# Attention and feed-forward on eight cores: four buffers for the score maxima, the down weights loaded behind them, transposes one product later, masks of two key blocks by one product

## The chip, the cores and the metric

The kernel runs on all eight NeuronCores of one Trainium2 chip, as one program on each. Each core has a matrix engine (TensorE, PE in the profile), VectorE (DVE), ScalarE (ACT), GpSimd (POOL) and SyncE (SP), which here issues every DMA. The metric is the device time of the slowest core, in microseconds (us). Cores 2b and 2b + 1 share batch b: one takes the even queries, the other the odd ones, so no core waits for another.

## The reference

A transformer layer with a causal attention and a gated feed-forward part, each with a residual and a layer norm behind it. What matters here is the attention:

```python
qkv = (x @ w_qkv).reshape(b, s, 3, HEADS, HEAD_DIM)      # b=4, s=1024, 512 wide, 16 heads of 32
scores = einsum('bqhd,bkhd->bhqk', q / sqrt(HEAD_DIM), k)
scores = where(causal_mask, scores, -1e10)
attn = softmax(scores)
out = einsum('bhqk,bkhd->bqhd', attn, v).reshape(b, s, HIDDEN) @ w_out
x = layernorm(x + out)
# feed-forward: Hadamard transform, W_up and W_gate, silu * up, Hadamard transform, W_down
x = layernorm(x + ffn(x))
```

## The kernel before

Each core has 512 queries (four tiles of 128) and 1024 keys of its batch. First come the projections: q and k are split into a high and a low part, kept in stacks of 96 rows (`q_stacks`, `k_stacks`) over four heads each, and v is kept as `v_all`. The pairs of heads 0 to 3 are put into the stacks straight from what the projections left; the pairs 4 to 7 come later from DRAM (`load_pair`, L365, transfers q_stacks<-q_parts and k_stacks<-k_parts), into the place of pairs 0 to 3.

**Row products.** The softmax subtracts each query's maximum. The kernel finds it ahead of the scores proper: `row_item` on TensorE (L919) multiplies queries by keys, query on the partition, in five products a head ("row" items r = 0 to 4), and VectorE takes their maxima (L751 masked, L755 plain, L759 joins the halves) into `neg_max`. When a head's five are done, its maxima [128 queries x 4] are transposed by TensorE (L907, a "turn" item) and VectorE copies the [4 x 128] result into `neg_row` (L743). From there SyncE writes it as the 97th row of that head's `q_stacks` (`load_max`, L385, a transfer of 2 KB, q_stacks<-neg_row); the score product then adds it by itself, against a row of ones in `k_stacks`. `neg_row` has two buffers, used in turn by head: the copy of head h waits for the landed row of head h - 2 (semaphore `max_ld`).

**The items' order.** `row_items` writes one list that TensorE and VectorE both walk: the rows of head h, with the turn of head h - 1 behind row 0 of head h, and two of the four inverse items (L910, which spread the reciprocals of the row sums). An item uses one of two PSUM banks in turn, so item n on TensorE waits until VectorE has read item n - 2. The first `BEFORE` items run ahead of the score tiles. Twenty-four of them stand between the value projection's products, one item after each three products (L948). The rest of the list is dealt out over the score tiles, 2.25 a tile (`items_end`).

**Score tiles.** A pair of heads has five tiles, 40 in all, and a tile on TensorE is: the first of its items; `scores(g)`, where up to four products (L973, key on the partition) write the blocks of two heads into two banks; the masks, one bf16 product of the identity and a [128 x 64] mask for each block on the diagonal (L977), added into PSUM; the remaining items; and `times_v(g - 3)`, the products with `v_all` (L991). ScalarE takes the exponential of each tile (L598). The first tile of pair p waits for the rows of heads 2p and 2p + 1.

**SyncE's queue** is one list of issues with waits between, so an issue that waits holds up all those behind it. Around the change it is: two stores of k (L428, 1 MB each), two of the four loads of the down weights (`wd_raw`, L431, 1 MB each), the four rows of heads 0 to 3 (L385), then `wd_raw[3]` (L436), `wo_raw` (L438), and a loop over the tiles with the later rows, `store_o` (L399 and L401), `load_pair`, and the reciprocal rows (L409). GpSimd turns the down weights by butterflies (L499, L504), whose results are read from L525 on in the feed-forward part.

**The inverse.** The sums of four heads reach VectorE by DMA; it takes their reciprocal (`inverse`, L730) at tile `inverse_at(kt)`: 15, 25 and 35 for kt = 0, 1, 2. SyncE sends them on one tile later, and the inverse items of kt = 0 and 1 stand in tiles 19 and 30.

Of the kernel before, what the change touches and what calls it, by code (L numbers as in the profile page):

```python
# [13 lines left out]
P = 128  # L14
# [33 lines left out]
DIAGONALS = [[col for col, _, _ in pieces] for pieces in PIECES]  # L48
# [20 lines left out]
def row_items():  # L69


    items = []
    for h in range(H):
        for r in range(NR):
            items.append(("row", h, r))
            if r == 0 and h > 0:
                items.append(("turn", h - 1, 0))
            if r == 1 and h in (11, 15):
                items.append(("inverse", (h - 11) // 4, 0))
    return items + [("turn", H - 1, 0), ("inverse", 2, 0), ("inverse", 3, 0)]  # L80
# [25 lines left out]
def inverse_at(kt):  # L106

    return last_tile(4 * kt + 3) + LAG + 3
# [50 lines left out]
def build(nc, io):  # L159
# [8 lines left out]
    with ctx:  # L168
# [9 lines left out]
        neg_row = [sb(f"neg_row{s}", [TT, P], F32R) for s in range(2)]  # L178
# [50 lines left out]

        masked_rows = {r: at(f"masked_rows{r}", XR + 23040 + n * BANK, [BANK]) for n, r in enumerate(MASKED_ROWS)}  # L230
# [40 lines left out]
        max_ld = [sem(f"max_ld{s}") for s in range(2)]  # L271
# [69 lines left out]
        with nc.Block() as block:  # L341
            @block.sync
            def _(sp):
# [38 lines left out]
                def load_max(h):  # L382
# [3 lines left out]
                                 words(neg_row[h % 2][:, :])).then_inc(max_ld[h % 2], 16)  # L386
# [43 lines left out]
                for i in range(2):  # L430
                    sp.dma_start(wd_raw[i], io["wd"][i]).then_inc(wd_ld[i], 16)  # L431
                for h in range(PAIRS):
                    load_max(h)
                staged_wait(sp, q_staged[2:] + k_staged[2:])
# [253 lines left out]
            def _(dve):  # L688
# [43 lines left out]
                def row_item(n):  # L732
# [7 lines left out]
                    if kind == "turn":  # L740
                        if h >= 2:
                            dve.wait_ge(max_ld[h % 2], 16 * (h // 2))
                        nc.vector.tensor_copy(neg_row[h % 2][:, :], b[0:TT, 0:P]).then_inc(rows_read, 1)  # L743
                        return
# [130 lines left out]
            def _(pe):  # L875
# [84 lines left out]
                def scores(g):  # L960
                    pair, pos = divmod(g, PER_PAIR)
                    if pos == 0:
                        for one in range(2):
                            pe.wait_ge(max_ld[one], 16 * (pair + 1))
# [10 lines left out]
                    last = {col // BANK: col for col in DIAGONALS[pos]}  # L975
                    for col in DIAGONALS[pos]:
                        mm = nc.tensor.matmul(out[:, col:col + G], eye[:, :], diagonal[:, :], start=False,  # L977
                                              stop=last[col // BANK] == col)
# [200 lines left out]
```

## Time and profile before

| what | us |
|---|---|
| median of 3 runs (lowest, highest) | 349.26 (348.8, 350.82) |
| the profiled execution, as timed | 348.0 |
| its span, the slowest core (7) | 346.2 |
| the other cores' spans | 335.0 to 345.1 |
| TensorE busy on core 7 | 320.2 (92%) |
| VectorE, ScalarE, GpSimd busy | 146.5, 140.4, 173.1 |
| DMA, share of 16 engines, queue of SyncE | 36.8% |

The profile is one execution on core 7, and its span runs from the first to the last instruction of the core. Busy time of TensorE is modelled, since its products overlap: a share of 92% doesn't say that the remaining 8% is all that could be gained. A row of a timeline gives the start, the length, engine, line, operation, output<-input and how many were merged; in brackets stands the idle time of the engine before it and what ended that.

### The profile page before, as it was taken

Reading aid. Unit: us, or ns where it says so; the run is one execution under the profiler, and the core shown is the slowest. Engines: PE = TensorE matmul, PEld = TensorE weight load, DVE = VectorE, ACT = ScalarE, POOL = GpSimd, SP = SyncE. Lnnn points to the kernel's source line nnn. Section 1 sums busy time; section 2 is a strip of 40 time slices with the busy share of each in tenths; the row PEclk is TensorE's granted clock in tenths of the full one; section 3 lists DMA queues with packets and bytes.
Section 4 is the critical chain, followed back from the end, with each engine's and each line's share of the span. In section 5 each row is a group of like instructions: output and inputs, shape, how many; then the busy total and the mean of one; then the engine's idle time right before and its main releaser. Section 6 shows DMA issues by size and latency. Waiting matters only on the chain.

```text
span 346.2 us, 4327 instructions; the slowest of 8 cores (335.0 to 346.2 us)
## 1 busy us (share of the span) xinstructions
PE 320.2 (92%) x1593; PEld 235.5 (68%) x1593; DVE 146.5 (42%) x342; ACT 140.4 (41%) x209; POOL 173.1 (50%) x86
## 2 busy tenths in 40 slices
PE   4799999918999899999999899999999999999993
PEld 1688888806655455555566578888888888888882
DVE  0444417705866568655144623323321123222256
ACT  2234521100554454556873845556542241322210
POOL 4515399902999999990032028868744522000000
PEclk9699999976999999999999999999999999999998
DMA  5978889990644364203133001321312210000002
GB/s 49 269 213 296 293 221 201 265 268 0 241 114 115 85 138 128 43 10 129 51 120 123 2 0 62 116 68 61 123 61 96 88 61 0 0 2 0 1 32 91
DMA packets 14541, 36.64 MB, mean 106 GB/s; under 512 B 3812, under 2 KB 4152, under 8 KB 13496
## 3 DMA queue, kind: packets, MB, share of 16 engines
q1 hardware_dynamic: 14520, 36.36, 36.8%
q8 instruction: 13, 0.21, 0.3%
q14 instruction: 8, 0.07, 0.1%
HBM read 26.80 MB, written 5.24 MB: 93 GB/s over the span
## 4 chain that ended last, share of the span: by engine, by line
PE 80%; DMA 9%; DVE 6%; issue 2%; ACT 2%; SPq 1%; DVEq 0%
PE psum L1084 25%; PE psum L1093 10%; PE psum L991 8%; PE psum L886 7%; PE psum L919 7%; PE psum L948 6%; PE psum L973 5%; DMA q_stacks<-neg_row 4%; PE psum L945 3%; DMA raw<-in_wqkv 3%; PE psum L1051 2%; PE psum L1070 2%; PE psum L910 1%; DMA o_half<-o_out 1%; PE psum L977 1%
## 5 line engine op out<-in xcount | busy, mean ns | idle before, releaser
L1084 PE MATMUL psum<-xt,wug_part 128*128 128x512 f32 x384 | 88.7, 389 | 0.1
L1084 PEld LDWEIGHTS psum<-xt,wug_part 128*128 128x128 f32 x384 | 72.0, 188 | 15.6 <-issue 0.5
L519 POOL TENSOR_TENSOR wug_part<-wug_raw,wug_part 128x1024 fp32r<-128x1024 f32 x16 | 38.4, 2403 | 58.2 <-ACT wug_part L591 58.2
L598 ACT ACTIVATE probs<-psum 128x1024 f32<-128x1024 f32 (+1 forms) x40 | 37.6, 940 | 40.4 <-PE psum L977 40.2
L919 PE MATMUL psum<-k_stacks,q_stacks 96*128 96x512 f32 (+1 forms) x96 | 37.1, 424 | 11.5 <-DVE neg_row L743 8.3
L751 DVE CUSTOM_DVE_ANT_0 masked_rows<-psum,row_mask 128x256 f32<-128x256 f32 (+1 forms) x64 | 34.4, 556 | 21.6 <-PE psum L919 21.1
L1093 PE MATMUL psum<-wd_hi,h_part 128*128 128x512 f32 x128 | 39.6, 389 | 0.0
L991 PE MATMUL psum<-probs,v_all 128*33 128x512 f32 (+7 forms) x256 | 38.4, 413 | 0.0
L849 DVE SCALAR_TENSOR_TENSOR hidden<-psum,ws_ug,silu 128x512 f32<-128x512 f32 x16 | 12.0, 751 | 58.3 <-PE psum L1084 58.3
L919 PEld LDWEIGHTS psum<-k_stacks,q_stacks 96*128 96x128 f32 x96 | 17.8, 195 | 24.6 <-DVE neg_row L743 9.6
L504 POOL TENSOR_TENSOR spare<-wd_raw 128x1024 f32<-128x1024 f32 x12 | 28.6, 2400 | 0.5
L504 POOL TENSOR_TENSOR wd_raw<-spare 128x1024 f32<-128x1024 f32 x12 | 28.1, 2364 | 0.5
L525 POOL TENSOR_TENSOR rot_part<-wd_raw,rot_part 128x512 fp32r<-128x512 f32 x16 | 20.4, 1298 | 15.2 <-ACT rot_part L648 15.2
L948 PE MATMUL psum<-wv_part,x_part 128*128 128x512 f32 x96 | 27.8, 417 | 0.0
L1093 PEld LDWEIGHTS psum<-wd_hi,h_part 128*128 128x128 f32 x128 | 24.0, 188 | 5.0
L666 ACT ACTIVATE silu<-psum,ws_ug 128x512 f32<-128x512 f32 x16 | 11.0, 690 | 37.8 <-PE psum L1084 37.8
L973 PE MATMUL psum<-q_stacks,k_stacks 97*128 97x448 f32 (+7 forms) x128 | 25.9, 314 | 0.0
L499 POOL TENSOR_TENSOR wd_raw<-wd_raw,ws_dp 128x2048 f32<-128x2048 f32 x4 | 18.3, 4577 | 15.1 <-ACT v_all L546 15.1
L755 DVE TENSOR_REDUCE neg_max<-psum 128x1 f32<-128x512 f32 x32 | 21.7, 688 | 9.5 <-PE psum L919 9.5
L973 PEld LDWEIGHTS psum<-q_stacks,k_stacks 97*128 97x128 f32 x128 | 22.0, 189 | 4.4 <-issue 3.0
L1093 PE MATMUL psum<-wd_lo,h_part 128*128 128x512 f32 x64 | 24.9, 389 | 0.0
L991 PEld LDWEIGHTS psum<-probs,v_all 128*33 128x33 f32 x256 | 11.6, 110 | 17.7 <-issue 14.9
(102 smaller groups left out, 409.4 us busy)
## 6 DMA issues: line engine op xcount, KB each, us to landing
wug_raw<-in_wug SPq DMA_DIRECT2D x16, 512.0 KB, 3.3
wd_raw<-in_wd SPq DMA_DIRECT2D x4, 1024.0 KB, 12.2
q_stacks<-q_parts SPq DMA_DIRECT2D x24, 128.0 KB, 3.1
k_stacks<-stage_k SPq DMA_DIRECT2D x24, 128.0 KB, 3.0
k_stacks<-k_parts SPq DMA_DIRECT2D x12, 256.0 KB, 4.4
raw<-in_wqkv SPq DMA_DIRECT2D x8, 256.0 KB, 7.9
q_parts<-stage_q SPq DMA_DIRECT2D x4, 512.0 KB, 9.6
k_parts<-stage_k SPq DMA_DIRECT2D x2, 1024.0 KB, 8.1
```

Of the source, the lines that this page charges most:

```text
L504: nc.gpsimd.tensor_tensor(dst[:, :, col], src[:, :, 0], src[:, :, 1], op).then_inc(bf_done, 1)
L519: nc.gpsimd.tensor_tensor(wug[f % 3][1], wug_raw[f % 2], words(wug[f % 3][0]), ALU.subtract).then_inc(wug_done, 1)
L598: nc.scalar.activation(probs[g % NP][:, 0:n], bank(2 * (g % 2), n), ACT.Exp, scale=SCALE).then_inc(exp_done, 1)
L751: mm = nc.vector.tensor_tensor_reduce(masked_rows[r][:, col:col + w], b[:, col:col + w], row_mask[:, BANK - w:], -1.0, -MASKED, ALU.add, A ...
L755: mm = nc.vector.tensor_reduce(out, b[:, col:col + w], AX.X, ALU.max, negate=True)
L886: mm = nc.tensor.matmul(bank(JOB_BANKS[job]), w_part[w][wp][:, k, m * P:(m + 1) * P], x_part[xp][:, k, :, 0, :], start=(k == 0 and n == 0) ...
L919: mm = nc.tensor.matmul(out[:, col:col + w], q[:, t * P:(t + 1) * P], k[:, k0:k0 + w], start=x == 0, stop=x == len(products) - 1)
L948: mm = nc.tensor.matmul(out, x_part[xp][:, k, m, :, :].rearrange("p o g -> p (o g)"), w_part[2][wp][:, k, :], start=x == 0, stop=x == 11)
L973: nc.tensor.matmul(out[:, col:col + w], ks[s][:, h4, kb * P:(kb + 1) * P], qs[s][:, h4, G * kb:QN], start=col % BANK == 0, stop=False)
L991: mm = nc.tensor.matmul(psum[rows, b + q0:b + QN], v_all[:, kb, 2 * pair + one, :], probs[g % NP][:, col:col + w], start=kb == 0, stop=kb ...
L1084: mm = nc.tensor.matmul(bank(banks[f % 2]), wug[f % 3][wp][:, which, k, :], xt[xp][:, k, :], start=x == 0, stop=x == 11)
L1093: mm = nc.tensor.matmul(bank(DOWN_BANKS[t]), h_part[hp][f % 4][:, t * P:(t + 1) * P], wd[wp][:, :, f, :], start=(f == 0 and n == 0), stop= ...
```

## The change

There are four edits.

1. `neg_row` gets four buffers (and `max_ld` four semaphores), laid in the arena instead of allocated by name. The copy of head h now waits for the row of head h - 4.
2. The loads of `wd_raw[0]` and `wd_raw[1]` move on SyncE's queue from ahead of the row of head 0 to behind the row of head 2.
3. The turn of head h - 1 stands behind row 1 of head h, no longer behind row 0, so `BEFORE` grows from 25 to 26 items and the tiles start one item further on. `inverse_at` gives 16 and 26 for kt = 0 and 1; kt = 2 stays at 35.
4. The masks: where both heads of a tile have a mask at columns `first` and `first + apart` of a bank, one product with the mask broadcast twice and an output in two pieces takes the place of two. A tile of four masks has two products, the last tile of a pair has one, the first keeps its two.

```diff
--- before.py
+++ after.py
@@ -45,7 +45,7 @@
     ((0, 0, 4), (256, 1, 4)),
 )
 
-DIAGONALS = [[col for col, _, _ in pieces] for pieces in PIECES]
+DIAGONALS = (((0, 0), (512, 0)), ((0, 448), (512, 448)), ((0, 384), (512, 384)), ((0, 320), (512, 320)), ((0, 256),))
 WO_FROM = NT - 9
 CLOSING = 4
 WIDTH = (1024, 1024, 1024, 1024, 512)
@@ -73,7 +73,7 @@
     for h in range(H):
         for r in range(NR):
             items.append(("row", h, r))
-            if r == 0 and h > 0:
+            if r == 1 and h > 0:
                 items.append(("turn", h - 1, 0))
             if r == 1 and h in (11, 15):
                 items.append(("inverse", (h - 11) // 4, 0))
@@ -105,7 +105,7 @@
 
 def inverse_at(kt):
 
-    return last_tile(4 * kt + 3) + LAG + 3
+    return last_tile(4 * kt + 3) + LAG + (4 if kt < 2 else 3)
 
 
 
@@ -175,7 +175,6 @@
         had = [sb(f"hadamard{s}", [P, P], F32R) for s in range(2)]
         select = sb("select", [KT, P], F32)
         neg = [sb(f"neg_max{s}", [P, 8], F32) for s in range(2)]
-        neg_row = [sb(f"neg_row{s}", [TT, P], F32R) for s in range(2)]
         su_ug = sb("su_ug", [P, KT], F32)
         su_dp = sb("su_dp", [P, FT], F32)
         ws = sb("ws_ug", [P, 2 * FT], F32)
@@ -227,6 +226,7 @@
         wo = [at(f"wo{s}", STACKS + s * 2048, [KT, D], F32R) for s in range(2)]
         row_mask = at("row_mask", XR + 22528, [BANK])
 
+        neg_row = [at(f"neg_row{s}", XR + 16384 + s * P, [P], F32R, TT) for s in range(4)]
         masked_rows = {r: at(f"masked_rows{r}", XR + 23040 + n * BANK, [BANK]) for n, r in enumerate(MASKED_ROWS)}
         sum_cols = [at(f"sum_cols{s}", XR + 26112 + s * 16, [QN * KT // P]) for s in range(2)]
 
@@ -268,7 +268,7 @@
         q_staged = [sem(f"q_staged{m}") for m in range(KT)]
         k_staged = [None, None] + [sem(f"k_staged{m}") for m in range(2, KT)]
         qk_ld = [sem(f"qk_ld{s}") for s in range(PAIRS)]
-        max_ld = [sem(f"max_ld{s}") for s in range(2)]
+        max_ld = [sem(f"max_ld{s}") for s in range(4)]
         rows_full, rows_read = sem("rows_full"), sem("rows_read")
         neg_done = sem("neg_done")
         s_full, exp_done = sem("scores_full"), sem("exp_done")
@@ -383,7 +383,7 @@
 
                     sp.wait_ge(rows_read, AT[("turn", h, 0)] + 1)
                     sp.dma_start(words(qs[h // 4 % 2][3 * DH:3 * DH + 1, h % 4, :]),
-                                 words(neg_row[h % 2][:, :])).then_inc(max_ld[h % 2], 16)
+                                 words(neg_row[h % 4][:, :])).then_inc(max_ld[h % 4], 16)
 
                 def store_o(pair):
 
@@ -427,10 +427,11 @@
                     sp.wait_ge(pj_done, JOBS.index(("k", m, 1)) + 1)
                     sp.dma_start(k_dram[:, m * P:(m + 1) * P, :].rearrange("c p n -> p c n"),
                                  words(stage_k[m]).rearrange("p c b o g -> p c (b o g)")).then_inc(k_staged[m], 16)
-                for i in range(2):
-                    sp.dma_start(wd_raw[i], io["wd"][i]).then_inc(wd_ld[i], 16)
                 for h in range(PAIRS):
                     load_max(h)
+                    if h == 2:
+                        for i in range(2):
+                            sp.dma_start(wd_raw[i], io["wd"][i]).then_inc(wd_ld[i], 16)
                 staged_wait(sp, q_staged[2:] + k_staged[2:])
                 sp.wait_ge(bf_done, BUTTERFLY)
                 sp.dma_start(wd_raw[3], io["wd"][3]).then_inc(wd_ld[3], 16)
@@ -738,9 +739,9 @@
                         return
                     dve.wait_ge(rows_full, n + 1)
                     if kind == "turn":
-                        if h >= 2:
-                            dve.wait_ge(max_ld[h % 2], 16 * (h // 2))
-                        nc.vector.tensor_copy(neg_row[h % 2][:, :], b[0:TT, 0:P]).then_inc(rows_read, 1)
+                        if h >= 4:
+                            dve.wait_ge(max_ld[h % 4], 16 * (h // 4))
+                        nc.vector.tensor_copy(neg_row[h % 4][:, :], b[0:TT, 0:P]).then_inc(rows_read, 1)
                         return
                     if r in MASKED_ROWS and h >= 1:
                         dve.wait_ge(rows_read, AT[("row", h - 1, r)] + 1)
@@ -961,7 +962,7 @@
                     pair, pos = divmod(g, PER_PAIR)
                     if pos == 0:
                         for one in range(2):
-                            pe.wait_ge(max_ld[one], 16 * (pair + 1))
+                            pe.wait_ge(max_ld[(2 * pair + one) % 4], 16 * ((2 * pair + one) // 4 + 1))
                     if g < 2:
                         pe.wait_ge(v_done, NB - 2 + 2 * g)
                     else:
@@ -972,10 +973,14 @@
                         w = QN - G * kb
                         nc.tensor.matmul(out[:, col:col + w], ks[s][:, h4, kb * P:(kb + 1) * P], qs[s][:, h4, G * kb:QN],
                                          start=col % BANK == 0, stop=False)
-                    last = {col // BANK: col for col in DIAGONALS[pos]}
-                    for col in DIAGONALS[pos]:
-                        mm = nc.tensor.matmul(out[:, col:col + G], eye[:, :], diagonal[:, :], start=False,
-                                              stop=last[col // BANK] == col)
+                    for first, apart in DIAGONALS[pos]:
+                        if apart:
+                            to = psum[:, (2 * (g % 2)) * BANK + first:(2 * (g % 2)) * BANK + first + 2 * apart]
+                            to = to.rearrange("p (n w) -> p n w", n=2)[:, :, 0:G]
+                            mask = diagonal[:, :].unsqueeze(1).to_broadcast([P, 2, G])
+                        else:
+                            to, mask = out[:, first:first + G], diagonal[:, :]
+                        mm = nc.tensor.matmul(to, eye[:, :], mask, start=False, stop=True)
                     mm.then_inc(s_full, 1)
 
                 def times_v(g):
```

**SyncE, from the stores of k to tile 5.** The difference of the two programs; the numbers tell the buffers apart, and the lines of the changed kernel are one higher and more.

```order
-L431 DMA wd_raw_131<-in_wd 128x2048
-L431 DMA wd_raw_132<-in_wd 128x2048
-L385 DMA q_stacks_51<-neg_row 1x4x128 x4
-L436 DMA wd_raw_134<-in_wd 128x2048
-L438 DMA wo_raw<-in_wout 128x2048
-L385 DMA q_stacks_52<-neg_row 1x4x128 x2
+L385 DMA q_stacks_51<-neg_row_95 1x4x128
+L385 DMA q_stacks_51<-neg_row_96 1x4x128
+L385 DMA q_stacks_51<-neg_row_97 1x4x128
+L434 DMA wd_raw_135<-in_wd 128x2048
+L434 DMA wd_raw_136<-in_wd 128x2048
+L385 DMA q_stacks_51<-neg_row_98 1x4x128
+L437 DMA wd_raw_138<-in_wd 128x2048
+L439 DMA wo_raw<-in_wout 128x2048
```

The two down weights (`wd_raw`) went from the first place to the fourth and fifth, with three of the four rows of maxima ahead of them and the fourth behind.

**TensorE, tile 9 (its score products L973 of width 256) to the start of tile 10, before.** L919 is a row product (128x256 x2 is row 0 of a head, here head 8), L977 a mask, L991 a product with v.

```order
L919 MATMUL psum<-k_stacks1_50,q_stacks1_52 128x512
L973 MATMUL psum<-q_stacks0_51,k_stacks0_49 128x256 x2
L977 MATMUL psum<-diagonal_mask,eye_bf16 128x64 x2
L919 MATMUL psum<-k_stacks1_50,q_stacks1_52 128x512
L991 MATMUL psum<-probs6_81,v_all_53 33x448 x2
L991 MATMUL psum<-probs6_81,v_all_53 33x64 x2
L919 MATMUL psum<-k_stacks0_49,q_stacks0_51 128x256 x2
L973 MATMUL psum<-q_stacks1_52,k_stacks1_50 128x512 x2
```

**The same place after the change**, where L920 is the row product, L974 the scores, L983 the mask and L996 the product with v.

```order
L920 MATMUL psum<-k_stacks1_50,q_stacks1_52 128x512
L974 MATMUL psum<-q_stacks0_51,k_stacks0_49 128x256 x2
L983 MATMUL psum<-diagonal_mask,eye_bf16 128x2x64
L920 MATMUL psum<-k_stacks0_49,q_stacks0_51 128x256 x2
L996 MATMUL psum<-probs6_81,v_all_53 33x448 x2
L996 MATMUL psum<-probs6_81,v_all_53 33x64 x2
L920 MATMUL psum<-k_stacks0_49,q_stacks0_51 128x512
L974 MATMUL psum<-q_stacks1_52,k_stacks1_50 128x512 x2
```

Row 0 of head 8 moved from the head of tile 10, behind the products with v of tile 6, to the place in tile 9 ahead of them, and the mask product of tile 9 is one with an output of 2x64.

## Rows read from the trace of the kernel before

**Rows 1.** Spans and mean granted clock, cores 6 and 7.

```profile
core 6: 344.2 us, clock 0.973
core 7: 346.2 us, clock 0.971
```

**Rows 2.** Stages of core 7: window, length, busy us of each engine, PEclk, DMA share, GB/s.

```profile
50.00:70.30 20.30, 20.27 (x93) 16.09 (x92) 12.48 (x39) 3.54 (x6) 19.40 (x9) 1.00 0.97 233
70.30:78.60 8.30, 0.01 (x1) 0.02 (x1) 0.34 (x2) 0.00 (x0) 0.00 (x0) 0.72 0.83 249
78.60:85.60 7.00, 6.24 (x17) 4.75 (x17) 3.75 (x12) 0.59 (x1) 0.82 (x1) 0.61 0.00 0
```

**Rows 3.** Waits, whole run of core 7: us in total, times, longest us.

```profile
DVE neg_row L743 <- DMA q_stacks<-neg_row: 9.6, 1, 9.6
...
PE psum L919 <- DVE neg_row L743: 8.3, 1, 8.3
...
PE psum L919 <- DVE neg_max L751: 3.0, 4, 1.0
```

**Rows 4.** Timeline of SyncE's queue (SPq), 60 to 87 us: start, us, line, transfer.

```profile
61.47 1.11 SPq L428 DMA_DIRECT2D k_parts<-stage_k  x2
62.62 2.63 SPq L431 DMA_DIRECT2D wd_raw<-in_wd  x2
65.31 20.69 SPq L385 DMA_DIRECT2D q_stacks<-neg_row  x4
```

**Rows 5.** Tile neg_row: its copies, ns min/median/max, first and last start.

```profile
L743 DVE CAST neg_row<-psum x16: 274/278/280, 57.7 to 160.1; 4x128 fp32r<-4x128 f32 x16
```

**Rows 6.** Chain that ended last, in order of time: start, us, what.

```profile
65.31 12.86 DMA q_stacks<-neg_row
...
102.63 3.21 DMA k_stacks<-k_parts
...
111.75 0.13 PE psum L977 x4
...
112.76 0.20 PE psum L907
...
128.03 1.05 PE psum L910 x2
```

**Rows 7.** Timeline of TensorE on core 6, at the hole.

```profile
76.76 0.80 PE L919 MATMUL psum<-k_stacks,q_stacks 96*128 96x512 f32 x1 [7.25 <-DVE neg_row L743]
```

**Rows 8.** Timeline of core 7, 50 to 92 us, TensorE's products around the hole.

```profile
65.56 0.40 PE L919 MATMUL psum<-k_stacks,q_stacks 96*128 96x512 f32 x1
...
66.49 0.40 PE L919 MATMUL psum<-k_stacks,q_stacks 96*128 96x512 f32 x1
...
68.36 0.27 PE L907 MATMUL psum<-eye,neg_max 128*4 128x128 f32 x1
...
78.59 0.79 PE L919 MATMUL psum<-k_stacks,q_stacks 96*128 96x512 f32 x1 [8.32 <-DVE neg_row L743]
...
83.87 0.52 PE L919 MATMUL psum<-k_stacks,q_stacks 96*128 96x256 f32 x2
```

**Rows 9.** Timeline of TensorE, tiles 5, 9 and 10.

```profile
94.56 0.71 PE L973 MATMUL psum<-q_stacks,k_stacks 97*128 97x512 f32 x2
...
104.35 0.47 PE L919 MATMUL psum<-k_stacks,q_stacks 96*128 96x512 f32 x1
...
105.97 0.47 PE L919 MATMUL psum<-k_stacks,q_stacks 96*128 96x256 f32 x2 [0.16 <-DMA k_stacks<-k_parts]
```

**Rows 10.** Timeline of GpSimd (POOL), 30 to 215 us.

```profile
151.36 4.68 POOL L504 TENSOR_TENSOR wd_raw<-spare 128x1024 f32<-128x1024 f32 x2
...
198.75 2.56 POOL L525 TENSOR_TENSOR rot_part<-wd_raw,rot_part 128x512 fp32r<-128x512 f32 x2 [15.18 <-ACT rot_part L648]
```

**Rows 11.** Timelines of VectorE and TensorE at the first reciprocal.

```profile
119.71 0.25 DVE L730 RECIPROCAL sum_cols<-sum_cols 128x16 f32<-128x16 f32 x1 [1.42 <-DMA o_half<-o_out]
...
120.69 0.50 PE L919 MATMUL psum<-k_stacks,q_stacks 96*128 96x512 f32 x1 [0.99 <-DVE neg_max L751]
```

## The prediction

> **What bounds the kernel now.** I read the cores first. Core 7 sets the time: 346.2 us of span, 348.0 us as timed, so 1.8 us lie around the span; core 6 ends 2.0 us before it [rows 1]. Then the stages of core 7 [rows 2]: TensorE is busy all through 50.0 to 70.3, does nothing for the next 8.30 us (0.01 us busy), and then works 7.0 us at a granted clock of 0.61, where it had 1.00 before. No other hole of that size stands between 50 us and the end of the attention. The waits name it [rows 3]: a key-maximum product (L919) waits 8.3 us on VectorE's copy `neg_row` L743, and that copy itself waits 9.6 us on the DMA q_stacks<-neg_row. It is the copy for head 2, which needs the buffer of head 0 back. SyncE's own rows say why it came late [rows 4]: two stores of 1 MB (L428) are issued from 61.47, two loads of 1 MB (`wd_raw`, L431) from 62.62 to 65.25, and only then, at 65.31, the 2 KB row of head 0, although its copy had been made at 57.7 [rows 5]. In the chain that ended last this row is under way for 12.86 us [rows 6]. A tiny transfer stands behind 4 MB, and with two buffers the third head cannot be turned until it has landed. Core 6 has the same wait, 7.25 us [rows 7].
>
> **The four buffers and the order of the DMAs.** With four buffers the first copy that waits for a landed row is that of head 4, and the rows of heads 0, 1 and 2 are issued ahead of both `wd_raw` loads. So the wait of 8.32 us goes whole: term **-8.3**. The clock goes with it. Before the hole the step of one row product and three value products takes 0.93 us (65.56 to 66.49); after it three such steps take 5.28 us (78.59 to 83.87), where 3 x 0.93 = 2.79 would do [rows 8]. The granted clock of 0.61 there [rows 2] is a stretch mostly at 1.2 GHz of 2.4. Term **-2.5**. Taken from both sides: if the clock fell all the same it is 0, and it can't be more than the 7.0 us stretch times 0.39, 2.7.
>
> What is late next is head 3. Its row stands behind the 2 MB that now leave when head 2's row has been issued: its transpose ran at 68.36 and now one step of 0.93 later, it and the copy take 0.27 and 0.28 [rows 5, 8], which is 69.8, and with SyncE's issue about 70.9. The queue carried 249 GB/s during the hole [rows 2], so these 2 MB take 8.4 us and are through at 79.3. The row itself is issued at 86.0 less 10.8, about 75 [rows 4], hence lands near 80. The first product that needs it is that of tile 5, which ran at 94.56 [rows 9] and now at 94.56 - 10.8 = 83.8. Some 4 us of cover: cost 0. The last `wd_raw` and `wo_raw`, 2 MB more, follow at 76 and are through near 88; heads 4 and 5 are wanted at tile 10, about 96. VectorE's copies wait for the row four heads back and no longer two.
>
> GpSimd's later butterflies start when `wd_raw` has landed, near 77 now. Even if they gained nothing, the last would end at 151.36 + 4.68 = 156.0, and GpSimd's first step on its result runs at 198.75, some 188 after the change [rows 10]: 32 us of cover, cost 0.
>
> **Turns one product later.** No product is added; fifteen of the sixteen transposes swap places with a row product, and the tiles take one item more ahead of tile 0. In favour: TensorE's waits on `neg_max` sum to 3.0 us in the attention [rows 3], the longest 1.0, and a turn that comes one product later no longer needs a maximum that VectorE has only just finished. It still needs its bank read. The 3.0 less the 0.99 of the inverse below leaves 2.0 as the best case, 0 is the worst; I take a quarter of it, since the two banks still alternate with the same VectorE work: **-0.5**. Against: the row product of head 8 moves from ahead of tile 10 to the end of tile 9, past a row product and the eight products of tile 6. Its inputs are the load k_stacks<-k_parts, issued at 102.63 and landed 3.21 us later [rows 6], and it waited for them already, by 0.16 us (105.97). That issue hangs behind head 6's row on SyncE and so on the turn, which stays at its place in tile 7. The product would now be ready where tile 9's last row product began, 104.35 [rows 9]: 105.97 - 104.35 = **+1.6** of new waiting. From the other side it is 0, if the load is issued and lands earlier by as much.
>
> **The inverse of key tile 0 (and 1) one tile later.** VectorE waits 1.42 us at 119.71 for o_half, and TensorE then 0.99 us at 120.69 [rows 11]. A tile is over 2 us of TensorE (from tile 5 at 94.56 to tile 10 at 105.97 [rows 9] five take 11.4), more than the 1.42, so the wait is covered: **-1.0**. The second reciprocal has the same wait but no hole of TensorE behind it: 0. Readers of both inverses are three tiles away or more: 0.
>
> **Masks of two blocks by one product.** Of the sixteen mask products of a pair of heads seven go, 56 in all eight pairs; the columns stay the same. Four products of 64 columns take 0.13 us in the chain [rows 6], so 32 ns each, near what 64 columns last at 2.4 GHz (27 ns). If a product of 2 x 64 columns takes what 128 columns last plus the same 5 ns, 58 ns, each merge saves 6 ns: **-0.3**. Bounds: at best a merged product costs what one costs now, 56 x 32 ns = 1.8 gained. At worst it costs what the nearest other product of 128 columns costs, the transpose at 0.20 us [rows 6], and 56 x (200 - 64) ns = 7.6 is lost. I take the value near the best, because the operands stay bf16, as in the row of 0.13, and the transpose is of f32. The Trainium skill (TensorE: Matmul & The Clock Gate, Back-to-back issue gap) speaks against the merge: it gives about 60 cycles for 64 columns and 134 for 128, so the merge would lose 14 cycles, by estimate 0.3 us over 56. By that page the sum would be 0.6 us higher; the trace's 32 ns sit above its 25 ns.
>
> **The sum.** -8.3 - 2.5 - 0.5 + 1.6 - 1.0 - 0.3 = -11.0. Against the profiled execution's 348.0 that is 337.0. The median of the runs shown is 349.26, 1.3 above it, and gives 338.3. I forecast **337.5**, between them. Core 6, with 7.25 of waiting, the same slow steps and the other terms, would end at about 334 of span, core 7 at 335.2, so core 7 stays the slowest.
>
> **The rivals.** *A: the hole moves to tile 5.* Rows of head 3 still stand behind 2 MB. For it: 12.86 us from issue to landing in the only row that shows such a case [rows 6]. If it takes that again, it lands at 88, tile 5 stands for 4.1 us, and the slow steps come back with up to 2.5. The gain shrinks to 4.4 to 6.9 and the time is about 343. Against: that case had 4 MB ahead of it, issued at most 4 us before, this one 2 MB issued 2 to 4 us before. The Trainium skill (DMA: Bandwidth & Descriptors, Queues, rings and completion order) says that each DMA engine takes descriptors in ring order; by that rule the row can't pass the weights, which the 12.86 us bear out, and A turns on the bytes ahead alone. Chance 0.10.
>
> *B: the wide masks are slow.* A broadcast operand and an output in two pieces have no row here. If such a product cost as much as the slowest plain one, half of 1.05 us for two [rows 6], the 56 would lose 56 x (525 - 64) ns = 25.8 and the kernel would end near 363, slower than before. It decides at about 255 ns a product, where 56 x (255 - 64) ns eat the other terms' 10.7. Against: the column count and type say 58. Chance 0.02.
>
> *C: another wait takes the hole's place in the stretch itself.* The remaining value products may be held by VectorE's row maxima, which run beside them, or by the 2 KB rows behind the two stores of L428 (needed only at tile 0, some 5 us after those land). If half of the 8.3 us stayed, the time is about 342. Against: from 50 to 70 us TensorE runs the same mixture 20.27 of 20.30 us busy [rows 2]. Chance 0.06.
>
> *D: the change doesn't do it.* The copy of head 2 might wait for something else that landed then. But the waits name that DMA [rows 3]. 349, chance 0.01.
>
> **Chances and range.** Forecast 0.81, A 0.10, C 0.06, B 0.02, D 0.01. A measurement of this kernel tells about 0.5% (1.7 us) from no change. The forecast, A and C are faster by more: faster 0.97; D is the same, 0.01; B is slower, 0.02. The range: downwards the best masks (1.5 more) and no new wait at head 8 (1.6 more) from 337.0, 333.9; upwards from 338.3 the slow clock kept (2.5) or half of C, 341 to 342. A's 343 stays outside. 334.0 to 342.0.
>
> **What would show it.** Right: no L919 waiting for `neg_row`, granted clock 1.00 from 50 us to tile 9; the L385 rows of heads 0 to 2 issued before `wd_raw`; tile 0 near 75; a wait of 1 to 2 us of L920 on k_stacks<-k_parts at about 94; no hole at the first reciprocal; four blocks' masks in 0.11 to 0.13 us; value products untouched. Wrong: L974 at tile 5 waiting for q_stacks<-neg_row (A), mask products over 100 ns apart (B), a stretch of row and value products with holes (C).

## The result and the profile after

The changed kernel takes 345.71 us (median of 20 runs, 341.26 to 352.24 but for one at 364.79) against 348.18 for the kernel before. The ratio is 0.9896 with a 95% interval of 0.9868 to 0.9924: 3.6 us faster (2.6 to 4.6), where 337.5 us, 11 us faster, was forecast and the range ended at 342. The change is an improvement, of a third of the size. The ratio leaves out executions that lie more than 1.5% above the fastest of their kernel or have one die slowed, 8 of the 20 after the change and the profiled one among them, and the medians of all 20 are 2.5 us apart. So the gain lies between 2.5 and 3.6 us by the way of counting.

The page of the profiled execution (347.01 us as timed, 1.3 above the median) is that of core 6, the slowest. First the cores:

```profile
core 0: 342.2 us, clock 0.964
core 1: 338.6 us, clock 0.984
core 2: 337.8 us, clock 0.985
core 3: 335.7 us, clock 0.984
core 4: 335.2 us, clock 0.980
core 5: 339.6 us, clock 0.974
core 6: 345.2 us, clock 0.965
core 7: 339.9 us, clock 0.970
```

Core 7 gained 6.3 us of its 346.2 [rows 1]. Core 6 was the faster one of the two before and gained nothing: 344.2 then, 345.2 now. Next the costliest groups on the page (busy us, mean ns, then idle just before them and what ended most of it):

```profile
PEclk9999999985899967999999999999999999999999
...
L996 PE MATMUL psum<-probs,v_all 128*33 128x512 f32 (+7 forms) x256 | 41.9, 444 | 0.0
L920 PE MATMUL psum<-k_stacks,q_stacks 96*128 96x512 f32 (+1 forms) x96 | 39.2, 450 | 2.4 <-DMA k_stacks<-k_parts 1.5
...
L974 PE MATMUL psum<-q_stacks,k_stacks 97*128 97x448 f32 (+7 forms) x128 | 29.4, 346 | 0.0
```

The 8.3 us that a row product waited for `neg_row` [rows 3] is gone: of the idle time ahead of L920 2.4 us are left, and `neg_row` isn't among what ended it, on any core. But the three groups of products, the same in number and shape as before, last 110.5 us together. What they last when the clock stays up is shown by a later run (below: 38.5, 36.3 and 25.9, 100.7 in all), so 9.8 us went into slower products. The line PEclk, in slices of 8.6 us, shows two dips, one in slices 9 to 11 and one in 15 and 16, where the kernel before had only the one behind its hole in this stretch. The windows of core 6 give their size (window, length, busy us of each engine, PEclk, DMA share, GB/s):

```profile
69.00:75.00 6.00, 5.14 (x24) 3.49 (x22) 4.51 (x13) 0.86 (x2) 0.56 (x1) 1.00 0.68 272
75.00:84.00 9.00, 9.00 (x33) 6.29 (x33) 5.26 (x16) 3.82 (x4) 8.84 (x4) 0.52 1.01 275
...
113.00:121.00 8.00, 7.52 (x50) 4.26 (x49) 4.86 (x16) 4.10 (x6) 7.92 (x4) 1.00 0.71 157
121.00:134.00 13.00, 11.77 (x44) 5.96 (x46) 4.82 (x14) 3.36 (x5) 12.84 (x6) 0.61 0.16 42
```

A granted clock of 0.52 over 9 us is a stretch almost all at 1.2 GHz of 2.4, with TensorE busy all through it: 33 products between 75 and 84 us, where core 7, whose clock stays at 1.00 there, runs 55. The Trainium skill (TensorE: Matmul & The Clock Gate, Part 1) says that the clock gate stands at half or at full rate and at nothing between, and the trace agrees: slices of 3 us show 0.50 or 1.00 except where a change falls in them. What TensorE did ahead of each fall is in its timeline on core 6 (start, us, line, what, and in brackets the idle time before it and what ended it):

```profile
73.04 0.27 PE L908 MATMUL psum<-eye,neg_max 128*4 128x128 f32 x1 [0.52 <-DVE neg_max L752]
73.65 0.50 PE L920 MATMUL psum<-k_stacks,q_stacks 96*128 96x512 f32 x1 [0.34 <-DVE neg_max L752]
...
99.22 0.47 PE L920 MATMUL psum<-k_stacks,q_stacks 96*128 96x256 f32 x2 [1.52 <-DMA k_stacks<-k_parts]
...
119.46 1.05 PE L996 MATMUL psum<-probs,v_all 128*33 128x512 f32 x4
122.23 1.23 PE L911 MATMUL psum<-sums,select 4*128 4x512 f32 x2 [1.72 <-DMA sums<-sum_cols]
123.39 0.80 PE L974 MATMUL psum<-q_stacks,k_stacks 97*128 97x256 f32 x2
...
125.22 1.92 PE L996 MATMUL psum<-probs,v_all 128*33 128x448 f32 x8
```

There are three new places where TensorE stands, on all eight cores. Ahead of tile 0 the turn waits 0.5 us for VectorE's maximum and the row product behind it another 0.3. Ahead of the row product of head 8 it waits 1.4 to 1.8 us for k_stacks<-k_parts, the wait that the forecast put at 1.6. And L911, the product that spreads the inverses of key tile 0, waits 1.4 to 1.8 us for its operand `sums`. Behind the last of these all eight cores run at 0.50, seven of them for 7 to 10 us and core 0 for 3: eight value products take 1.92 us at 125.22, and 1.06 at 99.62, at full clock. Behind the stall ahead of tile 0 cores 0 and 6 run at 0.50 for nearly 14 us, until 86 and 89, and these are the two slowest. Behind the k_stacks wait cores 0, 2 and 4 do, for 3 to 7 us.

SyncE's queue on core 6 tells why `sums` is late:

```profile
113.73 0.63 SPq L385 DMA_DIRECT2D q_stacks<-neg_row  x1
114.41 0.44 SPq L365 DMA_DIRECT2D q_stacks<-q_parts  x1
...
116.76 0.43 SPq L365 DMA_DIRECT2D k_stacks<-k_parts  x1
117.23 0.65 SPq L409 DMA_DIRECT2D sums<-sum_cols  x1
```

VectorE's reciprocal (L731) ran at 115.13 without a wait, as forecast. SyncE issues the 8 KB of `sums` one tile later by the program and behind six loads of q and k, at 117.23; with L911 at 122.23 they take 5.0 us from issue to use. Before the change the wait stood in front of VectorE's reciprocal [rows 11]; now it stands in front of TensorE's use of the result.

### The profile page after: what moved, and what is told of

Its sections match the earlier page's. It is cut to its first block, busy times and chain, and to the rows that moved or that the text cites. A ratio compares the mean times of both kernels' runs of the same rounds, so it can differ in the third digit from the quotient of the medians.

```text
span 345.2 us, 4213 instructions; the slowest of 8 cores (335.2 to 345.2 us)
## 1 busy us (share of the span) xinstructions
PE 326.2 (94%) x1537; PEld 237.3 (69%) x1537; DVE 146.8 (43%) x342; ACT 139.9 (41%) x209; POOL 172.8 (50%) x86
## 4 chain that ended last, share of the span: by engine, by line
PE 84%; DMA 6%; DVE 5%; SPq 2%; ACT 1%; issue 1%; DVEq 0%
PE psum L1089 25%; PE psum L1098 10%; PE psum L996 10%; PE psum L920 7%; PE psum L887 7%; PE psum L949 6%; PE psum L974 6%; PE psum L946 3%; DMA raw<-in_wqkv 2%; PE psum L1056 2%; PE psum L1075 2%; DMA sums<-sum_cols 2%; PE psum L911 1%; PE psum L983 1%; DMA k_stacks<-k_parts 1%
## 5 line engine op out<-in xcount | busy, mean ns | idle before, releaser
L520 POOL TENSOR_TENSOR wug_part<-wug_raw,wug_part 128x1024 fp32r<-128x1024 f32 x16 | 38.4, 2401 | 67.9 <-ACT wug_part L592 67.9
L996 PE MATMUL psum<-probs,v_all 128*33 128x512 f32 (+7 forms) x256 | 41.9, 444 | 0.0
L920 PE MATMUL psum<-k_stacks,q_stacks 96*128 96x512 f32 (+1 forms) x96 | 39.2, 450 | 2.4 <-DMA k_stacks<-k_parts 1.5
L974 PE MATMUL psum<-q_stacks,k_stacks 97*128 97x448 f32 (+7 forms) x128 | 29.4, 346 | 0.0
L974 PEld LDWEIGHTS psum<-q_stacks,k_stacks 97*128 97x128 f32 x128 | 24.8, 214 | 6.6 <-issue 5.0
L920 PEld LDWEIGHTS psum<-k_stacks,q_stacks 96*128 96x128 f32 x96 | 18.8, 211 | 13.4 <-DVE neg_max L756 4.0
L996 PEld LDWEIGHTS psum<-probs,v_all 128*33 128x33 f32 x256 | 12.3, 115 | 20.6 <-issue 17.4
L949 PE MATMUL psum<-wv_part,x_part 128*128 128x512 f32 x96 | 25.9, 396 | 0.0
L844 DVE TENSOR_TENSOR h_part<-hidden,h_part 128x512 fp32r<-128x512 f32 x16 | 12.2, 762 | 24.4 <-ACT h_part L661 24.4
```

What stands on the lines that cost most here:

```text
L520: nc.gpsimd.tensor_tensor(wug[f % 3][1], wug_raw[f % 2], words(wug[f % 3][0]), ALU.subtract).then_inc(wug_done, 1)
L920: mm = nc.tensor.matmul(out[:, col:col + w], q[:, t * P:(t + 1) * P], k[:, k0:k0 + w], start=x == 0, stop=x == len(products) - 1)
L949: mm = nc.tensor.matmul(out, x_part[xp][:, k, m, :, :].rearrange("p o g -> p (o g)"), w_part[2][wp][:, k, :], start=x == 0, stop=x == 11)
L974: nc.tensor.matmul(out[:, col:col + w], ks[s][:, h4, kb * P:(kb + 1) * P], qs[s][:, h4, G * kb:QN], start=col % BANK == 0, stop=False)
L996: mm = nc.tensor.matmul(psum[rows, b + q0:b + QN], v_all[:, kb, 2 * pair + one, :], probs[g % NP][:, col:col + w], start=kb == 0, stop=kb ...
```

## The experiments

In the expectations H is the theory that short new holes of TensorE, and the slow clock behind them, eat the gain; M that the wide masks do; K that the late load k_stacks<-k_parts does. Each gain below is (1 - ratio) x 348.2 us. The twelve kernels are called e1 to e12, in the order in which they stand here.

### Single edits, each undone or alone

**Buffers and DMA order only** (edits 1 and 2 of the change on the kernel before).

> The kernel before with the four buffers and the two loads of the down weights behind the row of head 2, and nothing else of the change. Theory H (short new holes of TensorE let its clock fall, and the clock eats the gain): the hole of 5 to 11 us is gone, no product waits over 0.6 us for k_stacks<-k_parts or for sums<-sum_cols, the granted clock is 1.00 from 50 us to 160 us on nearly all cores, and the kernel takes 0.97 of the time before (10 us less). Theory M (the merged masks let the clock fall): the same here, since the masks are the old ones. Theory Q (the gain was never there, as the slowest core is set by something else): 0.99, like the whole change.

Ratio 0.9752 (0.9706 to 0.9798), 339.73 us: 8.6 us faster, 5 more than the whole change. No clock falls before 117 us. What was left is another hole, on core 1 among others:

```profile
121.97 4.54 POOL L500 TENSOR_TENSOR wd_raw<-wd_raw,ws_dp 128x2048 f32<-128x2048 f32 x1
...
122.38 4.68 DVE L773 TENSOR_TENSOR o_part<-o_half,o_part 128x512 fp32r<-128x512 f32 x1
...
126.99 0.68 DVE L752 CUSTOM_DVE_ANT_0 masked_rows<-psum,row_mask 128x512 f32<-128x512 f32 x1
...
127.73 0.80 PE L920 MATMUL psum<-k_stacks,q_stacks 96*128 96x512 f32 x1 [2.64 <-DVE neg_max L752]
```

VectorE's subtraction L773 takes 0.69 us in most places and 4.68 here: it ends 0.55 us after GpSimd's multiply L500 (121.97 + 4.54 = 126.51). The row maximum behind it comes late, TensorE stands 2.64 us, and on the four cores with such a hole (1, 3, 5, 6; 1.8 to 2.6 us) the clock falls behind it. So theory H's 0.97 with the clock up on nearly all cores was not quite reached.

**Without the later reciprocals** (the change with edit 3's second half undone).

```diff
-    return last_tile(4 * kt + 3) + LAG + (4 if kt < 2 else 3)
+    return last_tile(4 * kt + 3) + LAG + 3
```

> The changed kernel with the reciprocals at their old tiles 15 and 25. H: the wait of L911 on sums<-sum_cols (1.5 to 1.7 us in the changed kernel) is gone, and with it the 8 to 10 us of half clock behind it that all eight cores showed; the time falls by 4 to 6 us against the changed kernel, to about 0.975 of the time before; the reciprocal waits again (VectorE 1.4 us). M: the clock still falls at about 115 us, time 0.99 of before.

Ratio 0.9849 (0.9805 to 0.9892), 345.21 us. The wait for `sums` shrinks to 0.6 to 1.2 us, the hole behind the reciprocal is back with 1.2 to 1.4 and the one for k_stacks grew to as much as 4.4. Every core lost its clock somewhere. The expected 0.975 was missed, and the wait for `sums` did not go: undoing this part trades one wait for another.

**Without the wide masks.**

```diff
-                    for first, apart in DIAGONALS[pos]:
...
-                        mm = nc.tensor.matmul(to, eye[:, :], mask, start=False, stop=True)
+                    last = {col // BANK: col for col in DIAGONALS[pos]}
+                    for col in DIAGONALS[pos]:
+                        mm = nc.tensor.matmul(out[:, col:col + G], eye[:, :], diagonal[:, :], start=False,
+                                              stop=last[col // BANK] == col)
```

> The changed kernel with one mask product a block, as before. M: no stretch of half clock between 85 and 130 us, time about 0.975 of before. H: the falls of the clock are all there, behind the waits for k_stacks<-k_parts and sums<-sum_cols, and the time is within 0.3% of the changed kernel's.

Ratio 0.9891 (0.9846 to 0.9935), 346.15 us: the changed kernel's own 0.9896, with the same three waits. Behind the one for `sums` (1.6 to 1.9 us) the clock falls on five cores; on the other three, which waited 1.57, 1.59 and 1.84 us, it stays at 1.00 until a row maximum held up by L773 makes TensorE stand for another 2.0 to 2.6 us. M falls.

**Turns at their old place.**

```diff
-            if r == 1 and h > 0:
+            if r == 0 and h > 0:
                 items.append(("turn", h - 1, 0))
```

> The changed kernel with the transposes at their old place, behind row 0. H: the wait for k_stacks<-k_parts falls from 1.4 to 1.8 us to 0.6 or less and no clock fall stands behind it, nor one at the start of the tiles (73 us, two cores of the changed kernel); the fall behind sums<-sum_cols stays; time 2 to 4 us under the changed kernel, 0.98 of before. M: no difference to the changed kernel beyond 0.3%.

Ratio 0.9774 (0.9732 to 0.9816), 340.16 us. The intervals of this and of the changed kernel don't touch: one line costs 0.0122 x 348.2 = 4.2 us. The wait for k_stacks is 0.5 or less and no clock falls at 73 or 93 us. Ahead of tile 0 TensorE stands once, 0.46 us, and no longer twice in a row. The wait for `sums` is still there, 0.6 to 1.4 us, and the clock falls behind it on six cores; core 6 loses it only behind a hole of 2.29 us that the subtraction L773 makes, and core 0 keeps it.

**Buffers, order and masks** (edits 1, 2 and 4).

> Edits 1, 2 and 4 (buffers, the order of the loads, merged masks), without the later turns and the later reciprocals. H (holes of TensorE let the clock fall): like e1_buffers_only within 0.4%, 0.972 to 0.976 of the time before; the masks alone give 0.3 us or nothing. M (merged masks cost clock or time): over 0.5% slower than e1_buffers_only.

Ratio 0.9724 (0.9697 to 0.9751), 338.92 us. Against 0.9752 without the masks that is 1.0 us less, but each interval is up to 1.6 us wide to either side, so it isn't told from none. Core 7 stands 2.45 us behind the subtraction here and keeps its clock; core 4 stands 1.85 us and loses it.

### Mending one wait at a time

**Both loads of a pair at tile 5** (on the changed kernel; the six loads of heads 8 and 9 are issued together, without the waits between them).

```diff
-                        sp.wait_ge(s_full, g)
-                        load_pair(pair + PAIRS, after)
+                        if pair > 0 or after == 0:
+                            sp.wait_ge(s_full, g)
+                        if pair > 0:
+                            load_pair(pair + PAIRS, after)
+                        elif after == 0:
+                            for row in range(3):
+                                load_pair(PAIRS, row)
```

> The changed kernel with all three loads of heads 8 and 9 issued at tile 5. H: the wait of 1.4 to 1.8 us on k_stacks<-k_parts is gone, and with it the falls of the clock at 90 to 96 us; the stalls of 0.5 and 0.3 us ahead of tile 0 stay, and two or so cores of eight still lose the clock from 73 to 88 us; the wait on sums<-sum_cols stays. Time 1 to 3 us under the changed kernel, 0.983 of before. Rival K (the later turns cost through the k_stacks wait alone): no core loses the clock at 73 us, and the time is that of e4_no_turn, 0.977.

Ratio 0.98 (0.9772 to 0.9828), 342.22 us. The wait for k_stacks is 0.2 us or less on six cores (0.9 and 0.6 us on the others) and with it the fall of the clock at 90 to 96 is gone. That is 3.3 us from a wait of 1.4 to 1.8. The clock still falls behind the wait for `sums` on all eight cores and on three of them once more behind the subtraction, and core 1 lost it from 72 to 86 us, which K said would not happen.

**GpSimd's multiply in four pieces** (on edits 1, 2 and 4).

```diff
-                    nc.gpsimd.tensor_tensor(wd_raw[i], wd_raw[i], column_scale(i), ALU.mult).then_inc(bf_done, 1)
+                    for part in range(4):
+                        some = slice(4 * part, 4 * part + 4)
+                        mm = nc.gpsimd.tensor_tensor(wd_raw[i][:, some, :], wd_raw[i][:, some, :],
+                                                     column_scale(i)[:, some, :], ALU.mult)
+                    mm.then_inc(bf_done, 1)
```

> e5_buffers_masks with GpSimd's multiply L500 (4.6 us) cut into four of 1.2 us. H with a port: VectorE's o_part step L773 (0.69 us alone, 4.68 us where L500 runs beside it) waits for the end of the GpSimd instruction beside it; cut in four, its longest is under 2 us on every core, TensorE's hole behind it is under 0.6 us, no core loses the clock at 115 to 130 us, and the time is 1 to 3 us under e5_buffers_masks. Rival (the long step has another cause, as DMA traffic): L773 still has cases of 2.5 us and more.

Ratio 0.9632 (0.959 to 0.9674), 337.39 us: 3.2 us faster than the unsplit kernel. The subtraction takes 2.5 us at most, no longer 4.45, and no core's clock falls between 66 and 141 us. Two things speak for caution. The longest subtraction was expected under 2 us; core 1 has 2.51, beside GpSimd's L509 and not beside a piece of the multiply. And two of the six executions took 342.5 and 344.3 us, longer than any of the unsplit kernel's; they are outside the ratio, and by the medians of all executions (337.39 against 338.92) the gain is 1.5 us. So a gain is likely, its size isn't shown.

**`sums` issued ahead** (edits 1, 2 and 4 with the later reciprocals, but SyncE issues `sums` in the reciprocal's own tile, ahead of that tile's loads of q and k, instead of a tile later behind them).

```diff
-    return last_tile(4 * kt + 3) + LAG + 3
+    return last_tile(4 * kt + 3) + LAG + (4 if kt < 2 else 3)
...
+                    for kt in range(2):
+                        if inverse_at(kt) == g:
+                            load_inverse(kt)
...
-                    for kt in range(3):
+                    for kt in range(2, 3):
                         if inverse_at(kt) + 1 == g:
```

> Edits 1, 2, 4 and the later reciprocals, with the transfer sums<-sum_cols of kt 0 and 1 issued in the reciprocal's own tile, ahead of that tile's load_pair; no later turns. H: the wait of L911 on sums<-sum_cols, 0.9 to 1.8 us in e4_no_turn, is gone on every core, and so is the hole of 1.0 at the first reciprocal; what is left is L773 on some cores. Time 1 to 2 us under e4_no_turn, 0.970 to 0.974 of before. Rival (the sums are late because the reciprocal is, not because of the queue): a wait of over 0.8 us remains.

Ratio 0.9573 (0.9544 to 0.9602), 334.15 us: 14.9 us faster than the kernel before, 5.3 more than without these lines, and well below the expected 0.970 to 0.974. SyncE's queue and TensorE's products on core 6:

```profile
106.19 0.65 SPq L409 DMA_DIRECT2D sums<-sum_cols  x1
106.89 0.47 SPq L365 DMA_DIRECT2D q_stacks<-q_parts  x1
```

```profile
111.95 1.12 PE L914 MATMUL psum<-sums,select 4*128 4x512 f32 x2
```

The reciprocal ran at 105.91 and `sums` left at 106.19; the product that wants it (L914 here, L911 in the changed kernel) finds it there. The clock of every core is 1.00 from 66 to 141 us, and the page has the groups of products at their full speed:

```profile
L999 PE MATMUL psum<-probs,v_all 128*33 128x512 f32 (+7 forms) x256 | 38.5, 413 | 0.0
L923 PE MATMUL psum<-k_stacks,q_stacks 96*128 96x512 f32 (+1 forms) x96 | 36.3, 414 | 1.2 <-DVE neg_max L755 0.8
...
L977 PE MATMUL psum<-q_stacks,k_stacks 97*128 97x448 f32 (+7 forms) x128 | 25.9, 314 | 0.0
```

**The same with the multiply in four pieces.**

> e8_inverse_ahead with GpSimd's multiply cut in four, as in e7_split_scale. Theory H (holes of TensorE in the attention, and half clock behind them, are what is left): e8 has no core with a fallen clock in its profile, so the cut can only take the L773 cases of 2.4 us: 0 to 1 us less than e8, 0.953 to 0.958 of the time before. If e7's gain over e5 (3 us) had nothing to do with the clock, it comes again in full: 0.948.

Ratio 0.9604 (0.9545 to 0.9663), 334.44 us: no different. Where no hole is left for the slow subtraction to make, cutting GpSimd's multiply gives nothing that can be measured.

### The turns again, on kernels without the other waits

**`sums` ahead and the turns one product later** (e8 with `r == 1`; that is the changed kernel with `sums` ahead).

> The changed kernel (later turns included) with the sums' transfer ahead, so e8_inverse_ahead plus edit 3's turns. H: the turns bring back the wait of 1.4 to 1.8 us for k_stacks<-k_parts and the stalls of 0.5 and 0.3 us ahead of tile 0, and one to three cores of eight lose the clock from 73 us or from 93 us on; 4 to 8 us slower than e8, 0.970 to 0.980 of before. Rival S (the turns' cost is only their waits): no clock falls, 2 us slower than e8, 0.963.

Ratio 0.9792 (0.9748 to 0.9835), 341.01 us: 3.6 us better than the changed kernel, 7.6 us (0.0219 x 348.2) worse than the one before it. TensorE waits 1.3 to 2.4 us for k_stacks again and four cores lose their clock. Cores 0 and 3 lose it behind that wait. Cores 4 and 7, and core 0 a second time, lose it behind another: the subtraction (L776) meets GpSimd's multiply again, and TensorE stands 2.0 to 2.6 us for the row maximum behind it. In the profile of the kernel without the later turns no core stands more than 0.5 us there. On core 4, the slowest:

```profile
60.00:126.00 66.00, 62.08 (x362) 37.64 (x360) 46.18 (x133) 27.83 (x34) 59.46 (x23) 1.00 0.62 177
126.00:133.00 7.00, 5.76 (x19) 3.31 (x19) 4.30 (x13) 2.17 (x4) 6.84 (x4) 0.57 0.17 38
```

```profile
121.94 4.64 DVE L776 TENSOR_TENSOR o_part<-o_half,o_part 128x512 fp32r<-128x512 f32 x1
...
127.24 0.79 PE L923 MATMUL psum<-k_stacks,q_stacks 96*128 96x512 f32 x1 [2.63 <-DVE neg_max L759]
```

**All waits mended, turns at their old place** (the kernel with `sums` ahead, the multiply in pieces and the early loads).

> e9 with the loads of heads 8 and 9 all at tile 5. H: the wait of 0.3 to 1.0 us on k_stacks<-k_parts goes; at most 0.5 us less than e9. It is the version meant to beat both kernels.

Ratio 0.9575 (0.9529 to 0.9621), 333.46 us. It is level with e8 and e9; the three beat both kernels by far, and none of them is told from the others.

**The same with the turns one product later.** This tells H from K: the load is early, so only the stalls that the turns make themselves are left.

> e11 with the later turns. H: without the k_stacks wait only the stalls ahead of tile 0 (0.5 + 0.3 us, and 1.1 us at L760 later on) are left of the turns' cost: some cores still lose the clock from 73 to 88 us, and the kernel is 2 to 5 us slower than e11. Rival K (the k_stacks wait was the turns' whole cost): the same as e11 within 0.3%.

Ratio 0.9725 (0.9681 to 0.977), 339.21 us: 5.2 us slower than the kernel that it differs from by one line. The wait for k_stacks is 0.2 us or less, but for 0.65 on core 4, whose clock stays up. What is left stands on core 7's timeline of TensorE and in its windows:

```profile
73.02 0.27 PE L920 MATMUL psum<-eye,neg_max 128*4 128x128 f32 x1 [0.52 <-DVE neg_max L764]
73.63 0.50 PE L932 MATMUL psum<-k_stacks,q_stacks 96*128 96x512 f32 x1 [0.34 <-DVE neg_max L764]
```

```profile
60.00:72.00 12.00, 12.00 (x57) 9.64 (x55) 8.78 (x28) 1.81 (x4) 8.92 (x4) 1.00 0.73 242
72.00:89.00 17.00, 16.14 (x62) 9.58 (x62) 9.50 (x33) 5.89 (x7) 12.91 (x8) 0.60 0.77 230
```

0.52 and 0.34 us of standing, 0.60 of the clock behind them. Core 6 has the same two stalls in the same execution and keeps 1.00; it does 96 products in those 17 us and core 7 does 62. Core 7 ends last, at 336.8 us, the others at 325.8 to 333.5. Every core has one more stall, of 1.1 us ahead of a turn near 140 to 150 us, and no clock falls behind it. K falls as the whole cost of the turns, H stands.

## Why the prediction was wrong

**The hole and its clock: right.** The wait for `neg_row` went whole on every core, and head 3's row held nothing up at tile 5, so rival A fell. The two terms, 10.8 us, stand against 8.6 (7.0 to 10.2) for these edits alone. What is missing was visible: with the first clock fall gone, four cores met another one behind the slow subtraction, and the slowest core of eight sets the time. That this is the whole difference of 2.2 us is argued: 10.8 lies only 0.6 us above the interval.

**Masks: right in kind, too small to be timed.** -0.3 was forecast. The two comparisons give 0.2 us against the masks and 1.0 for them, within intervals of 1 to 1.6 us each. In the traces two products of 2 x 64 columns hold TensorE for 0.09 to 0.10 us (90.85 to 90.94 on core 6), four of 64 held it for 0.13 (90.62 to 90.75 on core 7 before). That is some 48 ns for a wide product, where the forecast took 58; 56 merges at this rate gain about 1 us, as an estimate. The loss that the forecast quoted as the case against the merge doesn't show. Rival B fell.

**The wait of head 8: right in size, wrong in price.** +1.6 was forecast, 1.4 to 1.8 came. But the wait was priced as a wait only: freeing six cores of it gave 3.3 us.

**The later reciprocal: the term -1.0 failed by its last sentence, "Readers of both inverses are three tiles away or more: 0".** VectorE's wait and the 0.99 us hole did go. The reader of key tile 0's inverse, L911 in tile 19, is three tiles away, but the forecast didn't follow the DMA between them: one tile later by the program, six loads behind on the queue, then some 5 us until it is used. A hole of 1.0 us at full clock became one of 1.4 to 1.8 with the clock down on all eight cores behind it. Issued ahead, the same edit gives 5.3 us.

**The turns: the step "Turns one product later ... -0.5" failed in sign.** The forecast expected turns to need a maximum less fresh. At the start of the tiles it is the reverse: the turn and the row product behind it now wait one after the other, 0.5 and 0.3 us, where e1 has 0.46 at tile 0 and 0.38 some 5 us later (core 6). Head 8's product comes to its late load besides. One line costs 4.2 us on the changed kernel, 7.6 without the wait for `sums` and 5.2 on the kernel with every other wait mended. The 7.6 has the subtraction beside GpSimd's multiply in it. The 5.2 has no wait over 1.1 us in it, and on core 7 the stalls between 66 and 150 us grow by only 0.5 us, from 1.4 to 1.9. So nearly all of it is the clock.

**What all three misses share** is the clock. It was priced once, behind the big hole, with 0 and 2.7 us as its bounds, and taken as 1.00 everywhere else, though the forecast itself put a new wait of 1.6 us and moved others. A fall costs about half of the time at the low clock: 13 us at 0.61 on core 6 are 5 us. The change took 8.3 us of waiting out of one place and opened three short ones. The accounting from the slowest core before (7) to the slowest after (6) comes out near even: TensorE's idle time ahead of row products went from 11.5 us to 2.4, 9.1 less, and the three groups of products went from 101.4 (38.4, 37.1 and 25.9 on the page before) to 110.5, 9.1 more. The value projection, no longer slowed behind the hole, gives 1.9 us (27.8 to 25.9), and the idle time ahead of the turns and the inverse items takes 2.4 (0.7 to 1.6 and 0.4 to 1.9).

**Rival C** (another wait in the same stretch, about 342) came nearest in kind, but it looked for its wait among the value products, which ran without a hole; the waits came at tiles 0, 9 and 19.

**What stays open:** why after the same stall ahead of tile 0 some cores lose their clock and others don't. They were 0 and 6 in the changed kernel's profile, 5 and 7 in e12's, none in e10's. The wait for `sums` is no more certain: with the masks undone 1.84 us of it left core 1 at 1.00. Each kernel has one profiled execution, so how often each core falls isn't known. Nor do the runs say at what length of a stall the clock falls. Nor was it settled how the 5.3 us of e8 divide between the hole of 1.0 us and the subtraction, which no longer meets GpSimd's multiply there.

## What to carry to other kernels

Where TensorE sets the time and is near 90% busy, price a new wait as its length plus half of the slow stretch that may follow it, and on the unluckiest core: here a wait of 1.4 to 1.8 us, taken away by itself, was worth 3.3. When a producer and its reader are moved, follow the DMA that joins them through its queue, since its issue slot and what is queued ahead of it decide whether the reader waits. And when several edits go in together, take each one out by itself: two of these four gave 8.6 us, and a single line of a third gave 4 of them back.

## What the runs showed that was not expected

Short stalls bring TensorE's clock down inside a stretch that is otherwise busy: behind 0.52 + 0.34 us on two of eight cores, behind 1.4 to 1.8 us on all eight in one profile and on five in another, and then for 3 to 14 us. A hole of 1.0 us at the same place of the kernel before (core 7, at 120.69) left it at 1.00.

VectorE's subtraction of two operands in SBUF takes 0.69 us alone, and up to 4.68 next to an operation of GpSimd. It then ends 0.55 us behind that operation: at 127.06, with L500 ending at 126.51, on core 1 of e1, and in the kernel before, where L499 ends at 132.05 + 4.55 = 136.60, L772 ends at 134.26 + 2.89 = 137.15. On all eight cores of the kernel before it is 0.54 to 0.56 us. The Trainium skill (SBUF — State Buffer, SBUF: two separate sides) says that such an instruction of VectorE and one of GpSimd take a shared pair of ports in turn, each for the whole instruction. The trace agrees: the wait lasts as long as GpSimd's operation still has to run, and with the multiply in quarters the longest subtraction, 2.51 us, is one beside GpSimd's L509, an operation of 2.4 us.
